# Dense weight blocks per kind, bias columns split ahead of the next row products, and another order of the first transfers and TensorE work

### What is the reference?

```python
def _cross_attention(q_in, kv_in, wq, bq, wk, bk, wv, bv, wo, bo, bias_k, bias_v):
    b, q_len, _ = q_in.shape
    t = kv_in.shape[1]
    qh = (q_in @ wq + bq).reshape(b, q_len, H, K)
    kh = (kv_in @ wk + bk).reshape(b, t, H, K)
    vh = (kv_in @ wv + bv).reshape(b, t, H, K)
    kh = jnp.concatenate([kh, jnp.broadcast_to(bias_k, (b, 1, H, K))], axis=1)
    vh = jnp.concatenate([vh, jnp.broadcast_to(bias_v, (b, 1, H, K))], axis=1)
    scale = jnp.sqrt(jnp.asarray(K, q_in.dtype))
    logits = jnp.einsum('bqhk,bthk->bhqt', qh, kh) / scale
    weights = jax.nn.softmax(logits, axis=-1)
    ctx = jnp.einsum('bhqt,bthk->bqhk', weights, vh).reshape(b, q_len, H * K)
    return ctx @ wo + bo
...
    x = x + _cross_attention(layer_norm(x, ...), xf_1, ...)   # layer 1
    x = x + _cross_attention(layer_norm(x, ...), xf_2, ...)   # layer 2
    h = jax.nn.gelu(layer_norm(x, ...) @ w_fc1 + b_fc1, approximate=False) @ w_fc2 + b_fc2
    return x + h                                              # then the second block
```

### What was edited?

Three things are changed. In HBM, each kind of weights becomes a tensor of its own, in which the block of one group is dense (128 rows of 4 KB behind each other) where it was a strided slice. GpSimd's list has `split_bias(4)` ahead of `products(5)` and `adds(5)`, and `split_bias(6)` ahead of `adds(7)`; `adds(5)` and `adds(6)` are no longer halved around other work. The first block of k weights is transferred ahead of x, and TensorE turns the first keys and does `X()` before it turns the first norm.

```diff
--- before.py
+++ after.py
@@ -296,12 +296,12 @@
                     wait(sp, used[kind], g - SLOTS + 1)
                     if kind == "o":
                         wait(sp, "bvw_done", g - SLOTS + 1)
-                    sp.dma_start(wring(g, kind), a["wgroups"][g, :, KIND_AT[kind][0]:KIND_AT[kind][1]]
+                    sp.dma_start(wring(g, kind), a["w" + kind][g]
                                  ).then_inc(sem(f"w{kind}_in{g % SLOTS}"), 16)
 
             sp.dma_start(ctxT[:].rearrange("p c n -> p (c n)"), a["ctxT"]).then_inc(sem("ctx_in"), 16)
+            group_loads(0, "k")
             sp.dma_start(x_sb[:].rearrange("p t d -> p (t d)"), a["x"]).then_inc(sem("x_in"), 16)
-            group_loads(0, "k")
             sp.dma_start(consts[:], a["consts"]).then_inc(sem("const_in"), 16)
             group_loads(0, "qvo")
             sp.wait_ge(sem("rowc_zero"), 1)
@@ -390,10 +390,9 @@
             split_bias(0)
             pool.wait_ge(sem("bo_in"), 16)
             products(0); adds(0); products(1); adds(1, 0); split_bias(1); adds(1, 1); products(2); adds(2); split_bias(2)
-            products(3); adds(3); split_bias(3); products(4); adds(4); products(5); adds(5, 0); split_bias(4); adds(5, 1)
-            products(6); adds(6, 0)
+            products(3); adds(3); split_bias(3); products(4); adds(4); split_bias(4); products(5); adds(5); products(6)
             root(1)
-            split_bias(5); adds(6, 1); products(7); adds(7); split_bias(6); split_bias(7)
+            split_bias(5); adds(6); products(7); split_bias(6); adds(7); split_bias(7)
             low_weights(0, (0,))
             root(2)
 
@@ -623,9 +622,9 @@
             pe.wait_ge(sem("pool_const"), 1)
             A(0, "k")
             keep_warm(WARM_FIRST[0], FREE)
-            turn_norm(0)
             turn_first_keys()
             X()
+            turn_norm(0)
             keep_warm(WARM_FIRST[1], FOLD + 1)
             pe.wait_ge(sem("const_in"), 16)
             Bk(0); A(0, "v"); Tw(0); turn_first_values(); C(0); E(0)
@@ -1306,7 +1305,7 @@
                   "q": np.concatenate([wq.reshape(D, NG, GH, K).transpose(1, 3, 2, 0),
                                        v[f"{l0}bq{n + 1}"].reshape(NG, GH, K).transpose(0, 2, 1)[..., None]], 3).reshape(NG, P, GH * QW),
                   "o": wo.reshape(NG, GH, K, D).transpose(0, 2, 1, 3).reshape(NG, P, GW)}
-        groups.append(np.concatenate([k_rows[kind] for kind in KINDS], 2))
+        groups.append(k_rows)
     per_layer = lambda name: np.concatenate([cols(v[f"{l0}{name}{n + 1}"].reshape(-1)) for n in range(LAYERS)], 1)
     norms = [(v[f"{l0}ln{n}_scale"], v[f"{l0}ln{n}_offset"]) for n in ("1", "2", "_mlp")]
     norms.append((v[l1 + "postnorm_w"], np.zeros(D, np.float32)))
@@ -1320,7 +1319,7 @@
     }
     rows_of = lambda w: w.reshape(-1, P, w.shape[-1]).transpose(1, 0, 2).reshape(P, -1)
     shared = {
-        "wgroups": np.concatenate(groups, 0),
+        **{"w" + kind: np.concatenate([rows[kind] for rows in groups], 0) for kind in KINDS},
         "bo": np.stack([v[f"{l0}bo{n + 1}"] for n in range(LAYERS)]).reshape(1, LAYERS, D),
         "consts": np.concatenate([packed[name] for name in CONSTS], 1),
         "rows": np.stack([v[l0 + "b_fc2"], v[l1 + "mlp_b2"], v[l1 + "kv_b"][1::2], v[l1 + "out_b"]]),
```

### What does the profiler show before the change?

One profiled execution on the slowest core, in us unless ns is written; L12 is line 12 of the kernel. 1 busy time (PEld: TensorE's weight loads), 2 busy tenths in 40 slices (PEclk: granted clock), 3 DMA queues, 4 the chain that ended last, 5 costly groups with the idle time before them and its releaser, 6 DMA issues.

```text
span 172.5 us, 3013 instructions; the slowest of 8 cores (168.0 to 172.5 us)
## 1 busy us (share of the span) xinstructions
PE 152.2 (88%) x1120; PEld 117.4 (68%) x1122; DVE 101.9 (59%) x211; ACT 84.1 (49%) x155; POOL 74.3 (43%) x97
## 2 busy tenths in 40 slices
PE   6779779799995699799998699988997999988993
PEld 2245547577793696567987659967995765655993
DVE  0503346507994135988887677558687876216741
ACT  3003423524533304444565968963788668453620
POOL 4300959589575856920027089004899100010000
PEclk9978999999999789999999999999999999999999
DMA  3999999999999940786860000000000000000001
GB/s 48 170 238 299 318 316 276 291 355 309 284 273 340 313 170 8 228 313 212 332 260 2 0 0 0 4 0 0 0 0 0 6 0 4 2 0 0 4 0 61
DMA packets 6642, 23.43 MB, mean 136 GB/s; under 512 B 739, under 2 KB 1763, under 8 KB 5988
## 3 DMA queue, kind: packets, MB, share of 16 engines
q1 hardware_dynamic: 6628, 23.24, 43.3%
HBM read 22.98 MB, written 0.26 MB: 135 GB/s over the span
## 4 chain that ended last, share of the span: by engine, by line
PE 39%; issue 16%; DMA 13%; POOL 13%; SPq 7%; DVE 6%; ACT 5%; POOLq 1%; DVEq 0%
PE ps L458 33%; DMA ring<-in_wgroups 13%; POOL w_lo L357 5%; SPq L299 5%; POOL rowc L383 3%; POOL bvw L374 2%; PE ps L570 2%; ACT Kst L990 1%; ACT gT L985 1%; PE ps L488 1%; DVE hT_lo L1143 1%; PE ps L526 1%; DVE pn L1109 1%; DVE pT_lo L1086 1%; DVE hT_hi L1140 1%
## 5 line engine op out<-in xcount | busy, mean ns | idle before, releaser
L383 POOL TENSOR_TENSOR rowc<-rowc,bvw 128x256 f32<-128x256 f32 x32 | 24.5, 765 | 2.3
L374 POOL TENSOR_TENSOR bvw<-ring,consts 128x1024 f32<-128x1024 f32 x8 | 15.2, 1895 | 8.4 <-DMA ring<-in_wgroups 8.2
L458 PE MATMUL ps<-ring,ctxT 128*64 128x256 f32 x128 | 15.9, 383 | 2.5 <-DMA ring<-in_wgroups 2.4
L349 POOL TENSOR_TENSOR rstd<-vareps,mhalf 128x2 f32<-128x2 f32 x4 | 2.8, 711 | 33.2 <-DVE vareps L1284 20.4
L357 POOL TENSOR_TENSOR w_lo<-ring,w_hi 128x2048 fp32r<-128x2048 f32 x3 | 13.8, 4588 | 6.1 <-ACT w_hi L946 5.9
L458 PEld LDWEIGHTS ps<-ring,ctxT 128*64 128x64 f32 x128 | 9.4, 136 | 7.8 <-issue 3.8
L458 PE MATMUL ps<-warm 128*128 128x512 bf16 x40 | 13.2, 480 | 1.5 <-POOL warm L336 1.3
L1256 DVE TENSOR_REDUCE mx<-ps 128x2 f32<-128x640 f32 x16 | 13.1, 823 | 1.9 <-PE ps L458 1.4
L907 ACT ACTIVATE fold_raw<-ps 128x514 f32<-128x514 f32 x8 | 4.8, 599 | 14.5 <-PE ps L458 14.5
L458 PE MATMUL ps<-VW_hi,pT_hi 128*128 128x256 f32 x32 | 10.4, 325 | 1.4 <-DVE pT_lo L1086 1.4
L1065 DVE TENSOR_TENSOR kT<-ps,bkd 128x256 f32<-128x256 f32 x8 | 3.4, 421 | 12.8 <-PE ps L488 9.5
(11 more groups left out here) (177 smaller groups left out, 432.8 us busy)
## 6 DMA issues: line engine op xcount, KB each, us to landing
ring<-in_wgroups SPq DMA_DIRECT2D x24, 512.0 KB, 20.4
ring<-in_wgroups SPq DMA_DIRECT2D x8, 514.0 KB, 20.8
ring<-in_wmlp SPq DMA_DIRECT2D x4, 1024.0 KB, 12.9
l1w<-in_l1w SPq DMA_DIRECT2D x1, 1024.0 KB, 11.7
rows_bc<-in_rows SPq DMA_DIRECT2D x4, 128.0 KB, 12.5
x_sb<-in_x SPq DMA_DIRECT2D x1, 256.0 KB, 4.1
out<-out_sb SPq DMA_DIRECT2D x2, 128.0 KB, 1.8
consts<-in_consts SPq DMA_DIRECT2D x1, 83.0 KB, 7.8
```

The lines of the kernel that those rows point to most:

```text
L374: nc.gpsimd.tensor_tensor(bvw[:], wring(g, "o").rearrange("p (h d) -> p h d", d=D), const("biasv", g * GH, (g + 1) * GH).unsqueeze(2).broa ...
L383: nc.gpsimd.tensor_tensor(rowc[:, g // NG], rowc[:, g // NG], bvw[:, h], ALU.add).then_inc(sem("rowc_done"), 1)
L458: return pe.matmul(o, w, r, start=start, stop=stop, **k)
```

### What were the times without the change?

| | |
|---|---|
| time, median of 2 runs | 178.61 us (174.17 and 183.06) |
| the profiled execution | 174.31 us, span of its slowest core 172.5 us |
| spans of the cores | 168.0 to 172.5 us |
| TensorE busy (slowest core) | 152.2 us, 88% |
| GpSimd (POOL) busy | 74.3 us, 43% |
| DMA | 23.43 MB, mean 136 GB/s |
| idle of VectorE ahead of its first reading of x | 4.4 us, ended by the DMA |
| group loads (32 of 512 to 514 KB) | median 20.4 and 20.8 us from issue to landing |

### What was expected?

The slowest core sets the time: core 1's span of 171.1 us less its 1.8 us wait gives 169.3; 1.8 above the span gives 171.1, and at most 0.5 for dense blocks gives 170.6 us, range 167.8 to 174.3.

### What happened to the run time?

The kernel now needs 3.6% less time.

The kernel after the change takes 169.34 us (median of 11 runs, 167.57 to 170.85); the kernel before took 175.01 us beside it (median of 10). The ratio is 0.964, 95% interval 0.960 to 0.969: 3.6% faster, some 6 us. The profiled execution took 168.93 us; its cores span 163.7 to 167.1 us, where they spanned 168.0 to 172.5 us. Some executions of a kernel are slow because the cores of one die run at a lower clock; the times here are medians of all executions, and every ratio is of the others alone, so a ratio can differ from the quotient of its two times.

The account below looks back on a forecast made before the run.

Parts of the forecast that it names:

- The list holds TensorE: Between 50 and 66 us GpSimd's order delays group 4's bias columns; TensorE's idle wait, 3.23 us in core 0, would go.
- The low clock behind the hole goes as well: In the 8 us behind TensorE's idle wait for group 4's bias columns, clock 0.79 costs core 0 about 1.7 us more.
- the forecast for this part: Core 1, span 171.1 us, waits only 1.8 us for group 4's bias columns and would end near 169.3 us.
- The k block ahead of x is worth nothing, since the first product with wq waits for both: At the start, keys come perhaps 2 us earlier but x as much later; Bk(0) waits for both, so nothing is won.
- its two shifts: At the start, A(0) moves up from 9.88 us by perhaps 2 us; x comes later than 5.30 us by as much.
- Dense blocks are worth at most half a microsecond: In the weight loads, a slightly better rate wins at most half a microsecond, as TensorE hardly waits after 26 us.
- A 4 KB stride of dense rows might be read more slowly: Over 60 us of group loads, 8% less rate makes blocks 5 us later, time about 176 us; slower had chance 0.06.
- the list's term: The new GpSimd list takes the time to 171.1 us, from core 1's 169.3 plus 1.8 above the span.
- that of the layout: The term for dense blocks in the weight loads, at most half a microsecond.

### Why was the prediction right in its sum and wrong in its parts?

The prediction was 170.6 us, with a range of 167.8 to 174.3; measured was 169.34. It forecast faster, and so it came. But it put nearly all of the gain on the reordered GpSimd list, and the runs put some two thirds of it on the dense weight blocks. The main cause of the measured outcome is the layout: with dense blocks alone the kernel took 0.976 of the time before (0.967 to 0.985; 4.3 us less), with the new list alone 0.988 (0.980 to 0.997; 2.1 us less), with the other order of the first transfers alone 0.999. With everything but the dense blocks it took 0.989 (0.985 to 0.994), and with them 0.964.

- **"The list holds TensorE": right.** Before it turned group 4's folded weights, TensorE waited 3.23 us in core 0, and 2.3 us in the median core, for bias columns that GpSimd could have split at once. With the list alone this wait is 0 in all eight cores, and no wait for a block of weights replaces it.

- **"The low clock behind the hole goes as well": right, but given back later.** Before, the granted clock between 54 and 66 us was 0.86 in four of eight cores; with the list alone it was 1.00 in all eight. The layernorm ahead of layer 2 was turned 2.9 us earlier (63.4 us against 66.2). The turn of the MLP's layernorm, however, came only 1.9 us earlier (97.8 us against 99.7). Between the two turns TensorE idles for some 2 us around the last probabilities, before as after (the waits for the probabilities, `pn` and `pT_lo`, are 0.6 and 1.4 us in both). Before, one core of eight took over 34.5 us for the stretch between the turns; with the list alone five did, with the whole change four. The windows of core 4 and of core 3 after the change, which did the same work (PEclk is the third number from the end):

```profile
86.00:88.00 2.00, 0.59 (x5) 0.35 (x5) 1.22 (x3) 1.42 (x2) 0.00 (x0) 1.00 0.00 0
88.00:90.00 2.00, 2.00 (x12) 2.00 (x13) 1.03 (x1) 2.00 (x4) 0.00 (x0) 0.65 0.00 0
90.00:92.00 2.00, 2.00 (x12) 1.88 (x13) 1.15 (x5) 1.91 (x3) 0.34 (x1) 0.50 0.00 0
92.00:94.00 2.00, 2.00 (x9) 0.81 (x10) 1.59 (x3) 0.00 (x0) 1.68 (x4) 0.50 0.00 0
```

```profile
86.00:88.00 2.00, 0.59 (x5) 0.35 (x4) 1.22 (x3) 1.54 (x3) 0.00 (x0) 1.00 0.00 0
88.00:90.00 2.00, 2.00 (x19) 2.00 (x19) 1.34 (x3) 2.00 (x4) 0.00 (x0) 1.00 0.00 0
90.00:92.00 2.00, 2.00 (x16) 1.06 (x16) 1.14 (x6) 1.80 (x2) 1.03 (x2) 1.00 0.00 0
```

  Both cores are busy for 0.59 us of 86 to 88 us. Core 4 then falls to 0.50 of the clock (1.2 GHz), core 3 stays at 1.00 (2.4 GHz); the stretch took 36.7 us in one and 33.4 in the other, and core 4 became the slowest core. So the list was priced at 3.2 us on the time and brought 2.1 by itself (interval 0.6 to 3.6); together with the other order of the first transfers, which brought nothing alone, it brought 1.9 (1.1 to 2.7). With the list alone the profiled execution had a slowest core of 170.4 us, where the forecast for this part was 169.3. Of the seven kernels with the new list, one profiled execution each, six had three to five of eight cores slowed there and one had one; of the three with the old list the kernel before had one, that with dense blocks alone two and that with the first transfers alone none. That is 27 of 56 cores against 3 of 24. Cores that kept their clock mostly took 33.4 to 33.5 us for the stretch with the list and 33.1 to 33.2 without, as TensorE's wait for the low half of the turned norm (`hT_lo`) grew from 0.9 to 1.3 us. That the list itself brings the falls is thus likely from the counts and not shown; why one core falls after the same idle stretch and another doesn't was not found. The Trainium skill ("TensorE: Matmul & The Clock Gate", Part 1) says that the array's clock is gated by recent activity and that the moment of a change varies from run to run. The two cores above fit that so far as the same work ended in a fall in one (0.50) and in none in the other (1.00).

- **"The k block ahead of x is worth nothing, since the first product with wq waits for both": right, with its two shifts mis-sized.** It expected the keys some 2 us earlier and x as much later. Alone the new order measured 0.999; the first product of keys came 0.7 us earlier, x was read 4.2 us later, and the first product with wq (`Bk(0)`, which needs both) moved by 0.5 us.

- **"Dense blocks are worth at most half a microsecond": the step that failed.** It argued that packets stay at 4 KB, that the DMA engines are busy over 90% already, and that TensorE hardly waits for blocks after 26 us. All three are true (the packets are 6642 for 23.43 MB before and after), and none bears on the case. A busy DMA engine may be a slow one: from 5 to 11 us the engines of core 0 were busy for 0.96 of the time and moved 156 GB/s, and with dense blocks alone even the slowest of the eight moved 276 GB/s. And the place where TensorE did wait was ahead of 12 us, where its first product of keys waited 2.4 us for its block and the whole chain behind it (keys, folded weights, values) hung on it. With dense blocks alone the first product of keys started 1.8 us earlier, the first product with wq came at 11.3 us instead of 14.5, and the turn of group 4 was 3.5 us earlier. The prediction also left out that this early wait cost clock, as the later one did: six of eight cores fell below full clock behind it (0.50 to 0.71 between 11 and 13 us) and took 5.0 to 6.5 us from the first keys to the first product with wq; the two that kept it, and all eight with dense blocks alone, took 3.7 to 3.8. In the whole change it is x, now behind the k block, that the start waits for last, and the layout brings that too: x was read at 7.3 us, against 9.6 with the same order and strided blocks. The page had it in sight: its second slice has a DMA digit of 9 beside 170 GB/s, where later slices have 9 beside 300.

- **"A 4 KB stride of dense rows might be read more slowly": the opposite.** The stride that hurt was that of the old layout. Rows 16400 or 16384 bytes apart started late, first product with wq at 14.0 to 14.8 us, aligned or not; rows 4096, 4112, 16640 or 20496 bytes apart started at 11.3 to 12.7 us, aligned or not, dense or not. The Trainium skill ("DMA: Bandwidth & Descriptors", Latency and other measured facts) tells of rates that fall when rows in HBM lie a large power of two apart, from 207 GB/s at a pitch of 512 KiB to 103 at 4 MiB, with padding by 4 KiB or a contiguous layout as cures. The runs here agree on both cures, at a pitch of only 16 KB: 4 KB of padding gave 302 GB/s from 5 to 11 us against 190 without, and dense blocks 298. That page found 192 bytes of padding useless at a pitch of 4 MiB; 240 bytes, with every row aligned, gave 265 GB/s here.

That the time came out near was luck in part. The forecast gain was 3.7 us and the measured one about 6: the list's term was some 1.1 us too large (3.2 for 2.1), and that of the layout, put at half a microsecond, some 3.8 us too small (0.5 for 4.3). The time was missed by only 1.3 us since the errors cancel in part and the forecast set out from a single execution of 174.3 us, where the median of before was 175.0.

### What carries over to other kernels?

Read GB/s beside the DMA's busy share, slice by slice: a slice that is 90% busy at half of the rate of its neighbours is slow in its packets, and when it stands at the start, everything behind it moves. Look at the granted clock behind such a wait as well: here it made the loss of 1.8 us one of 3.2. Lay a block of weights dense in HBM, or at least pad its rows away from a pitch near 16 KB; that costs nothing on the chip. When a wait for another engine's list is removed, check the granted clock in the later idle stretches too: here 1 of the 2.9 us won had been given back by the next such stretch.

### What did the hardware show that was not expected?

- Eight cores that start to read rows 16400 or 16384 bytes apart get 162 to 190 GB/s each between 5 and 11 us (252 with q dense), and then 350 to 380 between 11 and 13 us; rows at the other distances get 265 to 302 from the start. Why only the first 10 us suffer so much was not found.
- Unaligned rows cost little or nothing at the start (302 GB/s at pitch 20496, unaligned, against 265 at pitch 16640, aligned; 278 at pitch 4112 against 298 at 4096). In the steady stretch dense aligned rows gave 330 GB/s, dense unaligned 321.
- The clock fell to half in some cores and not in others after one and the same stretch with some 2 us of idle time, at a cost of 1.4 to 3.6 us for the core. The wait of 2.3 to 3.2 us at 6 to 9 us did the same in six cores of the kernel before and not in the other two.
